# Image-column order in PSUM, whole tiles per bank, and another order of work at both ends of a group-norm and depthwise-convolution kernel

## The chip, the cores and the metric

The kernel runs on one core of one Trainium2 chip. The metric is device time in microseconds (us): the median of the kernel before is 1306.0 us over three runs (1304.9 to 1306.81). One execution was profiled; it took 1306.23 us, and its trace spans 1304.4 us from the first to the last instruction.

## The reference, cut to what matters

```python
# x: (32, 384, 56, 56) float32; depthwise kernels per channel
def dwconv(x, w, pad_h, pad_w):           # feature_group_count = 384
    return conv_general_dilated(x, w, (1, 1), ((pad_h, pad_h), (pad_w, pad_w)), ...)
def _gn(v, G=32, eps=1e-5):               # mean and variance over 12 channels x 56 x 56, per image
    return (g - mean(g)) / sqrt(var(g) + eps)
h = _gn(x)
out = dwconv(h, w77, 3, 3) + dwconv(h, w53, 2, 1) + dwconv(h, w35, 1, 2) \
    + dwconv(dwconv(h, w7w, 0, 3), w7h, 3, 0) + dwconv(dwconv(h, w5w, 0, 2), w5h, 2, 0) + bias
return x + out
```

All seven kernels fold into one 7 by 7 kernel and one bias per channel.

## The kernel before, in words

The 128 partitions are 32 images times 4 quarters of an image. A quarter has 14 rows of 56 columns (`ROWS`, `W`), and with three halo rows above and below 20 rows (`IR`). A group is 12 channels (`CG`), a chunk is 4 (`CHUNK`); there are 32 groups, 384 channels in all.

For each channel the normalised image is cut into nine tiles of 6 columns by 20 rows (120 values) and a rest of 2 columns. TensorE turns every tile by a float32 transpose, so that the 120 values stand on partitions (`transpose`, L711 and L714). ScalarE writes the float16 high part `xT` from PSUM (`high`, L464), VectorE the low part `xL` (`low`, L603). Then `convolve` (L742, L746, L753) multiplies each turned tile, as the stationary operand, by a band matrix, as the moving operand: the taps of this channel, spread so that one tile of 6 columns gives its share of up to 12 output columns by 14 rows. It does so three times: high part by high and low taps (L742), low part by high taps (L753); the rest takes one matmul (L746). The sums grow in two PSUM banks, `cps[:, 0]` and `cps[:, 1]`.

Before the change bank 0 holds output columns 29 to 55 and bank 1 columns 0 to 28, row by row: element (row r, column w) of a bank is at 27 r + w or 29 r + w. The fifth tile reaches into both banks, so that it takes two matmuls of 6 columns where the others take one. A moving operand is read as 14 rows of up to 12 adjacent float16 values, and its output is written as 14 pieces of up to 12 adjacent float32 values.

VectorE multiplies bank 0 by the channel's scale and adds it to x (`first_half`, L610). For bank 1 ScalarE writes the scaled result to SBUF as `y` (`second_half`, L470), and GpSimd adds it to x (L432). The sums are stored from there, a chunk at a time.

In step i of a group TensorE transposes channel i+2 and then convolves channel i. A bank is taken again once its reader is done (`first_done`, `y_ready`). VectorE does in a step: `first_half` of i, one to three pieces of the statistics of the next two groups (L575), `low` of i+2. ScalarE does: `second_half` of i, `normalise` of i+4 (L457), `high` of i+3. GpSimd does: its share of `normalise` (L363), now and then the rest columns and the halo rows, and the sum of i. Each engine works strictly in this written order.

SyncE's queue issues all loads of x (eight chunks ahead, in a ring of three groups), the stores, and for each chunk the bands of the next group: `load_band` from `taps_strip`, `load_bias`, `load_rest` from `rest_strip`. A band has 120 partitions (and 2 for the bias), each a window of 14 x 96 = 1344 float16 values; a rest band has 14 x 24 = 336 values on each of 120 partitions.

At the start GpSimd zeroes halos and strips; VectorE zeroes halos, does the first chunk's statistics, folds the weights (L617 to L646), and does the rest of the statistics. ScalarE's queue loads the ten small weights, saves the strips to DRAM, waits until they are saved, loads the first group's bands, and only then takes the square root for the first group's norm (L451). At the end the last chunk is stored whole, by SyncE, in four DMAs.

Of the kernel before, what the change touches and what calls it, by code (L numbers as in the profile page):

```python
# [5 lines left out]
def bass_groupnorm_dwconv_kernel(nc: bass.Bass, x, w77, b77, w53, b53, w35, b35, w7w, w7h, w5w, w5h, out):  # L6
# [20 lines left out]
    TW = 6  # L27
# [17 lines left out]
    LINE = CHUNK * 2 * OW  # L45
    RLINE = CHUNK * (RW + 1)
    RECORD = IR * LINE
    RUN = ROWS * LINE
    RRECORD = 3 * REST * IR * RLINE
    RRUN = ROWS * RLINE  # L50
    SPLIT = 29
    HALVES = ((SPLIT, W), (0, SPLIT))
# [10 lines left out]
    LATE = 2  # L63
    N_EARLY = 16

# [21 lines left out]
    with ctx:  # L87
# [7 lines left out]
        with ExitStack() as early:  # L95
# [19 lines left out]
            strip = sb_early("strip", [NB, IR, CHUNK, 2, OW], fp16)  # L115
            rstrip = sb_early("rstrip", [NB, 3, REST, IR, CHUNK, RW + 1], fp16)
            bstrip = sb_early("bstrip", [NB, 2, ROWS, CHUNK, 2, OW], fp16)
        y = sb("y", [P, 2, ROWS * SPLIT], fp32)
        z = sb("z", [P, 2, ZP], fp32)
        xL = sb("xL", [P, 3, NT * P], fp16)  # L120
# [5 lines left out]
        band = sb("band", [P, NCH, ROWS, CHUNK, 2, OW], fp16)  # L126
        rband = sb("rband", [P, NCH, ROWS, CHUNK, RW + 1], fp16)
# [48 lines left out]
        above_zeroed = sem("above_zeroed")  # L176
        below_zeroed = sem("below_zeroed")
        warm_set = sem("warm_set")
        outside_ready = sem("outside_ready")
# [10 lines left out]
        pad_ready = sem("pad_ready")  # L190
        z_ready = sem("z_ready")
# [58 lines left out]
        ZERO_PARTS = [(0, 0, CHUNK), (0, CHUNK, CG)] + [(j, 0, CG) for j in range(1, XRING)]  # L250

        def zeroed_part(e):
            return 1 if e == 0 else e // NCH + 2
# [13 lines left out]
        def load_rest(eng, g, k):  # L267
            dst = rband[0:KR, k, :, :, :].rearrange("p r c w -> p (r c w)")
            eng.dma_start(dst, bass.AP(rest_strip.tensor, (g * NCH + k) * RRECORD,
                                      [[RLINE, KR], [1, RRUN]])).then_inc(band_loaded[k], 16)  # L270

        @block.sync
        def _(sp):
# [9 lines left out]
            def store(g, slot, k):  # L283
                for q in range(Q):
                    dst = bass.AP(out.tensor, (g * CG + k * CHUNK) * H * W + q * PIX,
                                  [[C * H * W, B], [H * W, CHUNK], [1, PIX]])
                    sp.dma_start(dst, xin[q::Q, slot, k * CHUNK:(k + 1) * CHUNK, HALO:HALO + PIX]).then_inc(x_stored[k], 16)

            for e in range(AHEAD):
                part = zeroed_part(e)  # L290
                sp.wait_ge(above_zeroed, part)
                sp.wait_ge(below_zeroed, part)
                load(e // NCH, e // NCH, e % NCH)

            def steps(g):
                for k in range(NCH):
# [3 lines left out]
                    wait(sp, first_done, g * CG + (k + 1) * CHUNK)  # L300
                    wait(sp, sum_done, g * CG + (k + 1) * CHUNK)
                    store(g, g % XRING, k)
# [13 lines left out]
            for k in range(NCH):  # L316
                sp.wait_ge(x_stored[k], GROUPS * (16 * Q))

        @block.gpsimd
        def _(pool):  # L320
            for part, (j, i0, i1) in enumerate(ZERO_PARTS):
                nc.gpsimd.memset(xin[:, j, i0:i1, 0:HALO], 0.0).then_inc(above_zeroed, 1)
# [5 lines left out]
            nc.gpsimd.memset(strip[:, :, :, :, :], 0.0).then_inc(strip_zeroed, 1)  # L328
            nc.gpsimd.memset(rstrip[:, :, :, :, :, :], 0.0).then_inc(rstrip_zeroed, 1)
            nc.gpsimd.memset(bstrip[:, :, :, :, :, :], 0.0).then_inc(bstrip_zeroed, 1)  # L330
# [12 lines left out]
            pool.wait_ge(rstrip_zeroed, 1)  # L343
            pool.wait_ge(strip_ready, 1)
            for part, kind in enumerate((0, 1, 0)):
                for w in range(REST):
                    taps = strip[:, IR - TAPS:, :, kind, OW - TAPS + PAD - w:]
                    filled = nc.gpsimd.tensor_copy(rstrip[:, part, w, IR - TAPS:, :, 0:TAPS - PAD + w], taps)
            filled.then_inc(rstrip_ready, 1)

# [7 lines left out]
            def normalise_last(g, i):  # L358
                n = g * CG + i
                pool.wait_ge(pad_ready, (g * NCH + (i // CHUNK + 1)) * 2)  # L360
# [5 lines left out]
            def rest_high(g, k):  # L366

                chunk = g * NCH + k
                pool.wait_ge(pad_ready, (chunk + 1) * 2)
# [32 lines left out]

            pool.wait_ge(outside_ready, 1)
# [4 lines left out]
            pads(0, 0, 1)  # L408
            wait_saved(pool)
# [11 lines left out]
            def steps(g):  # L421
                late = 1 if g == 0 else 0
                for i in range(CG):
# [6 lines left out]
                    pool.wait_ge(y_ready, n + 1)  # L430
                    xs = x_half(g % XRING, i, 1)
                    nc.gpsimd.tensor_tensor(xs, xs, y[:, i % 2, :].rearrange("p (r w) -> p r w", w=SPLIT), ALU.add).then_inc(sum_done, 1)  # L432
# [15 lines left out]
        def _(act):  # L448
# [4 lines left out]
            def normalise(g, i):  # L453
                n = g * CG + i
                act.wait_ge(pad_ready, (g * NCH + (i // CHUNK + 1)) * 2)
# [10 lines left out]
            def second_half(g, i):  # L466
# [3 lines left out]
                nc.scalar.activation(y[:, i % 2, :].rearrange("p (r w) -> p r w", w=SPLIT), c_half(1), ACT.Identity,  # L470
# [47 lines left out]
            for i in range(4):  # L518
                normalise(0, i)
                if i >= 2:  # L520
                    high(0, i - 2)
# [289 lines left out]
```

## Time and profile before

| | |
|---|---|
| median of three runs | 1306.0 us |
| profiled execution, its span | 1306.23 us, 1304.4 us |
| PE (matmul) busy | 1249.1 us, 96% of the span, 15808 matmuls |
| DVE (VectorE) busy | 1152.8 us, 88% |
| ACT (ScalarE) busy | 1007.8 us, 77% |
| POOL (GpSimd) busy | 987.8 us, 76% |
| DMA | 401.44 MB, mean 308 GB/s |

Busy time is the sum of the time in which an engine works on an instruction. Matmuls overlap each other: the mean time of one, from its start until its result is written, is longer than the distance to the next. The chain of waits follows the work back from the last instruction and gives each engine the share of the span in which the end hung on it.

### The profile page before, as it was taken

Reading aid. Unit: us, or ns where it says so; the run is one execution under the profiler, and the core shown is the slowest. Engines: PE = TensorE matmul, PEld = TensorE weight load, DVE = VectorE, ACT = ScalarE, POOL = GpSimd, SP = SyncE. Lnnn points to the kernel's source line nnn. Section 1 sums busy time; section 2 is a strip of 40 time slices with the busy share of each in tenths; the row PEclk is TensorE's granted clock in tenths of the full one; section 3 lists DMA queues with packets and bytes.
Section 4 is the critical chain, followed back from the end, with each engine's and each line's share of the span. In section 5 each row is a group of like instructions: output and inputs, shape, how many; then the busy total and the mean of one; then the engine's idle time right before and its main releaser. Section 6 shows DMA issues by size and latency. Waiting matters only on the chain.

```text
span 1304.4 us, 39642 instructions
## 1 busy us (share of the span) xinstructions
PE 1249.1 (96%) x15808; PEld 1244.4 (95%) x15808; DVE 1152.8 (88%) x1731; ACT 1007.8 (77%) x1190; POOL 987.8 (76%) x1464
## 2 busy tenths in 40 slices
PE   0599999999999999999999999999999999999997
PEld 0599999999999999999999999999999999999997
DVE  8599999999999999999999999989999989999854
ACT  0478888888888888888888888888888888888885
POOL 5577777777777777777777777877777777777774
PEclk9999999999999999999999999999999999999999
DMA  9779898989898889899898889898989898989543
GB/s 360 255 282 321 321 324 319 328 317 324 318 325 322 324 318 320 320 324 318 322 320 319 322 318 328 314 325 316 327 315 329 317 324 319 324 318 328 189 151 149
DMA packets 138411, 401.44 MB, mean 308 GB/s; under 512 B 16082, under 2 KB 27827, under 8 KB 138228
## 3 DMA queue, kind: packets, MB, share of 16 engines
q1 hardware_dynamic: 135609, 395.88, 84.1%
q10 hardware_dynamic: 2619, 3.03, 0.7%
q8 instruction: 126, 2.06, 0.6%
q14 instruction: 57, 0.47, 0.1%
HBM read 243.27 MB, written 155.58 MB: 306 GB/s over the span
## 4 chain that ended last, share of the span: by engine, by line
PE 95%; DVE 2%; DMA 1%; ACT 1%; issue 0%; ACTq 0%; POOL 0%; POOLq 0%; DVEq 0%
PE cps L742 42%; PE tps L714 29%; PE cps L753 21%; PE tps L711 2%; PE cps L746 1%; DMA rest_strip<-rstrip 1%; PE cps L761 0%; DVE same L559 0%; DVE xin L552 0%; DVE bns L575 0%; ACT z L457 0%; POOL xin L355 0%; ACT bstrip L494 0%; ACTq L259 0%; DVE xL L603 0%
## 5 line engine op out<-in xcount | busy, mean ns | idle before, releaser
L742 PE MATMUL cps<-band,xT 122*128 122x168 f16 (+3 forms) x7680 | 672.7, 238 | 0.0
L432 POOL TENSOR_TENSOR xin<-xin,y 128x406 f32<-128x406 f32 x384 | 377.9, 984 | 254.9 <-ACT y L470 254.9
L742 PEld LDWEIGHTS cps<-band,xT 122*128 122x128 f16 x7680 | 565.7, 101 | 0.0
L603 DVE TENSOR_TENSOR xL<-tps,xT 120x1152 f16<-120x1152 f32 x384 | 514.9, 1341 | 4.3 <-ACT xT L464 4.3
L464 ACT ACTIVATE xT<-tps 120x1280 f16<-120x1280 f32 x384 | 470.1, 1224 | 3.6 <-PE tps L711 3.6
L714 PE MATMUL tps<-ident,z 128*120 128x128 f32 x3456 | 444.7, 274 | 16.2 <-ACT z L457 14.4
L470 ACT ACTIVATE y<-cps,chan 128x406 f32<-128x406 f32 x384 | 230.6, 600 | 244.0 <-PE cps L753 244.0
L753 PE MATMUL cps<-band,xL 122*128 122x168 f16 (+3 forms) x3840 | 400.1, 237 | 0.0
L714 PEld LDWEIGHTS tps<-ident,z 128*120 128x120 f32 x3456 | 379.4, 138 | 20.8 <-ACT z L457 16.8
L575 DVE BATCH_NORM_STATS2 bns<-xin 128x6 f32<-128x448 f32 x672 | 386.0, 612 | 0.0
L457 ACT ACTIVATE z<-xin,norm 128x720 f32<-128x720 f32 x384 | 377.1, 982 | 5.4 <-POOL xin L355 3.9
L610 DVE SCALAR_TENSOR_TENSOR xin<-cps,chan,xin 128x378 f32<-128x378 f32 x384 | 233.3, 608 | 121.6 <-PE cps L753 121.5
L753 PEld LDWEIGHTS cps<-band,xL 122*128 122x128 f16 x3840 | 278.1, 102 | 0.0
L363 POOL TENSOR_SCALAR z<-xin,norm 128x360 f32<-128x360 f32 x384 | 248.4, 647 | 8.8 <-PE tps L711 2.5
L355 POOL TENSOR_SCALAR xin<-xin,inside,norm 128x672 f32<-128x672 f32 x192 | 174.0, 907 | 0.2
L711 PE MATMUL tps<-ident,zr 128*120 128x128 f16 x384 | 84.4, 220 | 0.0
L746 PE MATMUL cps<-rband,xT 120*128 120x70 f16 x384 | 81.8, 213 | 0.0
L373 POOL TENSOR_SCALAR zf<-xin,norm 128x160 f32<-128x160 f32 x96 | 60.7, 632 | 0.0
L378 POOL CAST zr<-zf 128x320 f16<-128x320 f32 x96 | 43.4, 452 | 12.6
L711 PEld LDWEIGHTS tps<-ident,zr 128*120 128x120 f16 x384 | 51.3, 134 | 0.0
L384 POOL TENSOR_TENSOR zr<-zf,zr 128x160 f16<-128x160 f32 x96 | 47.2, 491 | 0.1
L761 PE MATMUL cps<-spread,same 128*128 128x12 f32 x64 | 11.7, 257 | 31.1 <-DVE spread L583 31.1
(69 smaller groups left out, 219.8 us busy)
## 6 DMA issues: line engine op xcount, KB each, us to landing
out_dram<-xin SPq DMA_DIRECT2D x384, 392.0 KB, 4.0
xin<-in_x_dram SPq DMA_DIRECT2D x192, 560.0 KB, 6.3
xin<-in_x_dram SPq DMA_DIRECT2D x192, 476.0 KB, 6.7
band<-taps_strip SPq DMA_DIRECT2D x93, 315.0 KB
rband<-rest_strip SPq DMA_DIRECT2D x93, 78.8 KB
band<-bias_strip SPq DMA_DIRECT2D x93, 5.2 KB
band<-taps_strip ACTq DMA_DIRECT2D x3, 315.0 KB
rest_strip<-rstrip ACTq DMA_DIRECT2D x1, 540.0 KB
```

The costliest lines, as they stand in the source:

```text
L355: nc.gpsimd.tensor_scalar(rows, rows, inside[:, side:side + 1], norm[:, g % XRING, 2 + side:3 + side], ALU.mult, ALU.add).then_inc(pad_rea ...
L363: nc.gpsimd.tensor_scalar(z_tiles(n, NT_ACT, NT), x_tiles(g % XRING, i, NT_ACT, NT), norm[:, g % XRING, 0:1], norm[:, g % XRING, 1:2], ALU ...
L432: nc.gpsimd.tensor_tensor(xs, xs, y[:, i % 2, :].rearrange("p (r w) -> p r w", w=SPLIT), ALU.add).then_inc(sum_done, 1)
L457: nc.scalar.activation(z_tiles(n, 0, NT_ACT), x_tiles(g % XRING, i, 0, NT_ACT), ACT.Identity, bias=norm[:, g % XRING, 1:2], scale=norm[:, ...
L464: nc.scalar.activation(xT[0:KP, i % 3, :], tps[0:KP, i % 2, 0:(NT + 1) * P], ACT.Copy).then_inc(hi_ready, 1)
L470: nc.scalar.activation(y[:, i % 2, :].rearrange("p (r w) -> p r w", w=SPLIT), c_half(1), ACT.Identity, scale=chan[:, n:n + 1]).then_inc(y_ ...
L575: return nc.vector.bn_stats(bns[:, s, :], xin[:, g % XRING, k * CHUNK:(k + 1) * CHUNK, at:at + STAT])
L603: nc.vector.tensor_tensor(xL[0:KP, i % 3, :], tps[0:KP, i % 2, 0:NT * P], xT[0:KP, i % 3, 0:NT * P], ALU.subtract).then_inc(lo_ready, 1)
L610: nc.vector.scalar_tensor_tensor(out=xs, in0=c_half(0), scalar=chan[:, n:n + 1], in1=xs, op0=ALU.mult, op1=ALU.add).then_inc(first_done, 1)
L714: nc.tensor.transpose(tps[0:KP, i % 2, t * P:(t + 1) * P], z[:, i % 2, t * KP:(t + 1) * KP], ident[:, :])
L742: nc.tensor.matmul(dst[:, :, col:col + cols], xT[0:KB, i % 3, t * P:(t + 1) * P], mats[part][:, :, off:off + cols], start=(t, part) == (sp ...
L753: last = nc.tensor.matmul(dst[:, :, col:col + cols], xL[0:KB, i % 3, t * P:(t + 1) * P], mats[0][:, :, off:off + cols], start=False, stop= ...
```

## The change

Four things change together.

1. The order in PSUM. A bank holds its outputs column by column: element (row r, column w) is at 14 w + r. The strips, and so the bands, are laid out the same way: for each column, channel and part a line of 20 values (`IR`), of which a matmul reads 14. A moving operand is then up to 12 pieces of 14 adjacent values, and its output one piece of up to 168 adjacent values. A band's window is 12 x 160 = 1920 values, a rest band's 5 x 80 = 400.
2. Whole tiles. The first four tiles go to bank 0 (columns 29 to 55), the other five whole to bank 1 (columns 0 to 34, 490 values of its 512). Columns 29 to 34 get a share from each bank; the sum of bank 1 on GpSimd therefore waits for `first_half` too.
3. The start. VectorE folds the weights before any statistics. ScalarE zeroes the bias strip, makes `same`, `outside` and `inside` (before on GpSimd and VectorE), and one of the first halos. SyncE's queue loads two of the small weights, and the first group's bands after six chunks of x. The third channel's transposes come after the first convolution.
4. The end. The last chunk is stored in three pieces; for the last channel VectorE adds both banks, and its store is split over two queues.

```diff
-    LINE = CHUNK * 2 * OW
-    RLINE = CHUNK * (RW + 1)
-    RUN = ROWS * LINE
-    SPLIT = 29
-    HALVES = ((SPLIT, W), (0, SPLIT))
+    LINE = CHUNK * 2 * IR
+    RLINE = CHUNK * IR
+    RUN = OW * LINE
+    RWINDOW = RW * RLINE
+    NT_FIRST = 4
+    HALVES = ((W - NT_FIRST * TW - PAD, W), (0, W - NT_FIRST * TW + PAD))
+    BANDS_AT = 6
+    N_SMALL = 8
+    LAST_PIECES = ((0, 2), (2, 3), (3, 4))
...
         def c_half(h):
-            c0, c1 = HALVES[h]
-            return cps[:, h, 0:ROWS * (c1 - c0)].rearrange("p (r w) -> p r w", w=c1 - c0)
+            return cps[:, h, 0:ROWS * WIDTHS[h]].rearrange("p (w r) -> p r w", r=ROWS)
...
         def load_band(eng, g, k):
-                                      [[LINE, IR], [1, TW], [1, RUN]])).then_inc(band_loaded[k], 16)
+                                      [[1, IR], [LINE, TW], [1, RUN]])).then_inc(band_loaded[k], 16)
...
         # sync
             for e in range(AHEAD):
+                if e == BANDS_AT:
+                    wait_saved(sp)
+                    sp.dma_start(chan[:, :], ...).then_inc(chan_loaded, 16)
+                    for k in range(NCH):
+                        load_band(sp, 0, k)
+                        load_bias(sp, 0, k)
+                        load_rest(sp, 0, k)
+                wait_zeroed(sp, e)
                 load(e // NCH, e // NCH, e % NCH)
...
         # gpsimd, sum of bank 1
-                    pool.wait_ge(y_ready, n + 1)
+                    if n < LAST:
+                        pool.wait_ge(first_done, n + 1)
+                        pool.wait_ge(y_ready, n + 1)
...
         # scalar, start
-            act.wait_ge(strip_saved, 32)
-            load_band(act, 0, 0)
...
-            wait_saved(act)
-            load_bias(act, 0, 0)
...
             standard_deviation(0)
+            act.wait_ge(norm_ready, 1)
+            rows = xin[:, 0, 0:CHUNK, HALO + PIX:SLOT]
+            nc.scalar.activation(rows, rows, ACT.Identity, bias=norm[:, 0, 3:4], scale=inside[:, 1:2]).then_inc(pad_first, 1)
...
         # vector
-            for s in range(PER):
-                statistics(0, s)
             dve.wait_ge(weights_loaded, 160)
...
-            for s in range(PER, NSTAT):
+            for s in range(NSTAT):
                 last = statistics(0, s)
...
+                if n == LAST:
+                    dve.wait_ge(half_done[1], n + 1)
+                    dve.wait_ge(first_done, n + 1)
+                    xs = x_half(g % XRING, i, 1)
+                    nc.vector.scalar_tensor_tensor(out=xs, in0=c_half(1), scalar=chan[:, n:n + 1], in1=xs,
+                                                   op0=ALU.mult, op1=ALU.add).then_inc(first_done, 1)
...
         # tensor
             for t in range(NT):
+                h = 0 if t < NT_FIRST else 1
                 reach = W - (t + 1) * TW - PAD
-                for h, (c0, c1) in enumerate(HALVES):
-                    a, b = max(reach, c0), min(reach + OW, c1)
-                    if a < b:
-                        spans[h].append((t, a - c0, b - a, a - reach))
+                a, b = max(reach, 0), min(reach + OW, W)
+                spans[h].append((t, a - HALVES[h][0], b - a, a - reach))
...
-                            nc.tensor.matmul(dst[:, :, col:col + cols], xT[0:KB, i % 3, t * P:(t + 1) * P],
-                                             mats[part][:, :, off:off + cols], start=..., stop=False, ...)
+                            nc.tensor.matmul(dst[:, col:col + cols, :], xT[0:KB, i % 3, t * P:(t + 1) * P],
+                                             mats[part][:, off:off + cols, :], start=..., stop=False, ...)
...
             def steps(g):
                     g2, i2, there = later(g, i, 2)
-                    if there:
+                    ahead = there and (g, i) != (0, 0)
+                    if ahead:
                         transpose(g2, i2)
...
                     convolve(g, i, i - late == SPREAD_AT and not last_group(g))
+                    if there and not ahead:
+                        transpose(g2, i2)
```

## Rows read from the trace of the kernel before

**Rows 1.** The page's chain that ended last: shares of the span by engine.

```profile
PE 95%; DVE 2%; DMA 1%; ACT 1%; issue 0%; ACTq 0%; POOL 0%; POOLq 0%; DVEq 0%
```

**Rows 2.** Busy time by stretch: span, PE, PEld, DVE, ACT, POOL, PEclk, DMA share, GB/s.

```profile
100.00:489.00 389.00, 389.00 (x4944) 387.80 (x4942) 355.05 (x531) 313.84 (x371) 303.16 (x450) 1.00 0.90 321
```

**Rows 3.** Groups by form in 100:489: count, busy us, mean ns, idle before.

```profile
L603 DVE TENSOR_TENSOR xL<-tps,xT 120x1152 f16<-120x1152 f32 x120 | 160.8, 1340 | 0.0
...
L464 ACT ACTIVATE xT<-tps 120x1280 f16<-120x1280 f32 x120 | 146.9, 1224 | 0.0
...
L432 POOL TENSOR_TENSOR xin<-xin,y 128x406 f32<-128x406 f32 x120 | 118.1, 984 | 76.2 <-ACT y L470 76.2
...
L363 POOL TENSOR_SCALAR z<-xin,norm 128x360 f32<-128x360 f32 x120 | 77.6, 646 | 2.0
L610 DVE SCALAR_TENSOR_TENSOR xin<-cps,chan,xin 128x378 f32<-128x378 f32 x120 | 72.9, 608 | 32.6 <-PE cps L753 32.6
L470 ACT ACTIVATE y<-cps,chan 128x406 f32<-128x406 f32 x121 | 72.7, 601 | 75.8 <-PE cps L753 75.8
...
L373 POOL TENSOR_SCALAR zf<-xin,norm 128x160 f32<-128x160 f32 x30 | 19.0, 633 | 0.0
```

**Rows 4.** Timeline of PE in 700:704: start us, us, line, count of matmuls.

```profile
700.21 0.22 PE L711 MATMUL tps<-ident,zr 128*120 128x128 f16 x1
700.26 0.87 PE L742 MATMUL cps<-band,xT 122*128 122x126 f16 x10
700.96 0.52 PE L753 MATMUL cps<-band,xL 122*128 122x126 f16 x5
701.31 0.89 PE L742 MATMUL cps<-band,xT 122*128 122x84 f16 x10
...
702.43 1.15 PE L714 MATMUL tps<-ident,z 128*120 128x128 f32 x9
```

**Rows 5.** PE's groups by form, whole span: count, busy us, mean ns of one.

```profile
L742 PE MATMUL cps<-band,xT 122*128 122x168 f16 x4608 | 489.8, 245 | 0.0
...
L742 PE MATMUL cps<-band,xT 122*128 122x84 f16 x1536 | 200.3, 214 | 0.0
...
L742 PE MATMUL cps<-band,xT 122*128 122x154 f16 x768 | 124.1, 244 | 0.0
L742 PE MATMUL cps<-band,xT 122*128 122x126 f16 x768 | 115.0, 233 | 0.0
```

**Rows 6.** DMA issues by line: count, KB each, us to landing.

```profile
out_dram<-xin SPq DMA_DIRECT2D x384, 392.0 KB, 4.0
```

**Rows 7.** Timeline of the start, 0:60: start us, us, engine, line, operation.

```profile
1.65 37.62 SPq L280 DMA_DIRECT2D xin<-in_x_dram  x32
...
7.26 0.29 DVE L557 TENSOR_REDUCE image<-ident 128x32 f32<-128x128 f32 x1
7.46 0.37 DVE L558 TENSOR_REDUCE quarter<-ident 128x4 f32<-128x128 f32 x1
...
16.93 0.37 DVE L617 TENSOR_TENSOR outer<-k7h,k7w 96x196 f32<-96x196 f32 x1
...
22.53 7.45 DVE L575 BATCH_NORM_STATS2 bns<-xin 128x6 f32<-128x448 f32 x14
...
39.35 0.20 ACT L451 ACTIVATE root<-tmp 128x1 f32<-128x1 f32 x1 [14.31 <-issue]
...
50.58 2.15 PE L714 MATMUL tps<-ident,z 128*120 128x128 f32 x9 [1.79 <-DVE xL L603]
...
52.62 1.43 PE L742 MATMUL cps<-band,xT 122*128 122x126 f16 x10
```

**Rows 8.** The chain of waits in order of time, a piece of the start.

```profile
25.95 9.30 DMA rest_strip<-rstrip
```

**Rows 9.** Timeline of the end, 1275:1305: PE's last matmuls, POOL's last sum.

```profile
1295.87 0.52 PE L753 MATMUL cps<-band,xL 122*128 122x84 f16 x5
...
1297.11 0.98 POOL L432 TENSOR_TENSOR xin<-xin,y 128x406 f32<-128x406 f32 x1 [1.18 <-ACT y L470]
```

More of the change, by code:

```diff
@@ L281, in load @@
                                  src).then_inc(x_loaded[slot][k], 16)
[L283 to L287, printed above, removed]
-            for e in range(AHEAD):
-                part = zeroed_part(e)
-                sp.wait_ge(above_zeroed, part)
-                sp.wait_ge(below_zeroed, part)
+            for dst, src, n in small[N_SMALL:]:
+                load_small(sp, dst, src, n)
+            for e in range(AHEAD):
+                if e == BANDS_AT:
+                    wait_saved(sp)
+                    sp.dma_start(chan[:, :], bass.AP(chan_dram.tensor, 0, [[0, P], [1, C]])).then_inc(chan_loaded, 16)
+                    for k in range(NCH):
[3 more added lines that the diff above has]
+                wait_zeroed(sp, e)
                 load(e // NCH, e // NCH, e % NCH)
@@ L299, in steps @@
                         load_band(sp, g + 1, k)
-                    wait(sp, first_done, g * CG + (k + 1) * CHUNK)
+                    if last_group(g) and k == NCH - 1:
+                        for i0, i1 in LAST_PIECES:
+                            n = g * CG + k * CHUNK + i1 - 1
+                            if n < LAST:
+                                sp.wait_ge(sum_done, n + 1)
+                                store(sp, g, k, i0, i1)
+                            else:
+                                sp.wait_ge(first_done, LAST + 2)
+                                store(sp, g, k, i0, i1, range(Q // 2))
+                        continue
                     wait(sp, sum_done, g * CG + (k + 1) * CHUNK)
-                    store(g, g % XRING, k)
+                    store(sp, g, k)
                     ahead = k + AHEAD
@@ L316, in _ @@
             for k in range(NCH):
-                sp.wait_ge(x_stored[k], GROUPS * (16 * Q))
+                more = len(LAST_PIECES) - 1 if k == NCH - 1 else 0
+                sp.wait_ge(x_stored[k], (GROUPS + more) * (16 * Q))
         @block.gpsimd
         def _(pool):
-            for part, (j, i0, i1) in enumerate(ZERO_PARTS):
-                nc.gpsimd.memset(xin[:, j, i0:i1, 0:HALO], 0.0).then_inc(above_zeroed, 1)
+            for part, (i0, i1) in enumerate(FIRST_ZEROS):
+                nc.gpsimd.memset(xin[:, 0, i0:i1, 0:HALO], 0.0).then_inc(above_zeroed, 1)
                 if part == 0:
@@ L341, in _ @@
                                   ones_at[CONST_AT:P, 1:2].unsqueeze(2).to_broadcast([P - CONST_AT, 3, P])).then_inc(const_ready, 1)
[L343 to L349, printed above, removed]
             def pads(g, k, side):
@@ L477, in _ @@
-            for dst, src, n in small:
-                act.dma_start(dst, bass.AP(src.tensor, 0, [[CHUNK * n, NB], [1, CHUNK * n]])).then_inc(weights_loaded, 16)
+            for dst, src, n in small[:N_SMALL]:
+                load_small(act, dst, src, n)
             act.wait_ge(warm_set, 1)
             nc.scalar.activation(warm[:, 1:2], warm[:, 0:1], ACT.Sqrt)
+            act.wait_ge(strip_zeroed, 1)
+            nc.scalar.activation(bstrip[:, :, :, :, :, :].rearrange("p x r c a w -> p (x r c a w)"),
+                                 strip[:, 0, 0, 0, 0:1].to_broadcast([NB, 2 * RUN]), ACT.Copy).then_inc(bstrip_zeroed, 1)
@@ L540, in _ @@
                 steps(g)
+            act.wait_ge(first_done, LAST + 2)
+            store(act, GROUPS - 1, NCH - 1, *LAST_PIECES[-1], range(Q // 2, Q))
         @block.vector
@@ L638, in _ @@
             dve.wait_ge(strip_zeroed, 1)
-            hi, lo = [strip[:, IR - TAPS:, :, part, OW - TAPS:].rearrange("p a c b -> p c a b") for part in range(2)]
+            hi, lo = [strip[:, OW - TAPS:, :, part, IR - TAPS:].rearrange("p b c a -> p c a b") for part in range(2)]
             scaled = kabs[:, :, :].rearrange("p c (a b) -> p c a b", b=TAPS)
```

166 lines of the change are left out of this document (97 added, 69 removed).

## The prediction

> **What bounds the kernel now.** I read the chain of waits first: 95% of the span hangs on PE [rows 1]. The stretch from 100 to 489 us, which holds ten whole groups, says that this is no average over different stages: PE is busy in all of its 389.00 us, at a granted clock of 1.00, the 2.4 GHz level [rows 2]. The groups in that stretch count 120 channels (each writes `xL` once) [rows 3], so a channel takes 389/120 = 3.24 us. The same rows give what the others need for a channel: DVE 355.05/120 = 2.96 us, ACT 313.84/120 = 2.62, POOL 303.16/120 = 2.53, and the DMA engines 0.90 x 3.24 = 2.92 [rows 2]. So PE sets the pace, but DVE and the DMA stand only 0.3 us behind it. Whatever PE saves beyond that is not seen. The reader should hold on to this: the idle times in front of DVE's, ACT's and POOL's work all name PE, or the `y` that comes from it [rows 3].
>
> **PE in the steady part.** The timeline shows a channel's 31 convolving matmuls: ten and five for bank 0 from 700.26 to 701.31, sixteen for bank 1 until 702.43, 2.17 us in all [rows 4]. The groups by form give differences: a matmul of 168 outputs means 245 ns, one of 154 means 244, one of 126 233, one of 84 214 [rows 5]. With x the distance that a 168 takes up, the first ten (two of 126, six of 168, two of 84) are 10x - 86 = 700 ns, so x = 78.5; a 126 takes 66.5, an 84 47.5. a 154 takes 77.5, near enough 78. The other kind of matmul in the timeline, 128 outputs in one piece, lets the next start after 0.05 us [rows 4]; 128/2.4 GHz is 53.3, so about 55. At that rate 168 would be 55 + 40/2.4 = 71.7, not 78.5: fourteen short pieces cost 6.8 ns more than one long one, 0.49 ns a piece. Where this arises, in reading the moving rows or in writing PSUM at row starts 27 or 29 elements apart, no row tells.
>
> The change takes away three matmuls in 31 (six of 84 become three of 168) and makes the output one piece. Three cases:
> - The cost is on the written side and goes: 126, 168 and 154 become 54, 71.7 and 66, so 3 x (54 + 7 x 71.7 + 66) = 1866 ns against 3 x (66.5 + 6 x 78.5 + 78 + 95) = 2132. PE saves 0.27 us, and needs 2.98 for a channel.
> - It is on the read side and stays 0.49 ns a piece, with 9, 12 and 11 pieces: 58.4, 77.5, 71.4, sum 2017. PE saves 0.115, and needs 3.13.
> - Nothing is saved but the split: 3 x (95 - 78.5) = 0.05, and PE needs 3.19.
> I take the first, because pieces of 11 cost as much as pieces of 12 (244 against 245 ns [rows 5]) although fewer values are read: that looks like pairs falling on alternating row starts in the output. Below it nothing suggests a loss on PE.
>
> **DVE in the steady part.** `first_half` reads 378 values of bank 0 that now lie 14 apart, where they were adjacent. No row shows a strided read of PSUM. From below it costs nothing, and a gain has no reason: DVE takes 0.946 ns a value whichever of the two big operations one compares ((1340 - 608)/(1152 - 378)), about one value a cycle, with rows of 27 or of 1152 [rows 3]. The nearest row with a stride is a reduction at the start: 128 values read 4 apart take 0.37 us, the same 128 read in order 0.29 [rows 7], 0.625 ns a value more, thus 0.24 us for `first_half`. The far end is GpSimd's: 160 scattered values take 633 ns where 360 in runs take 646 [rows 3], over twice as long a value; doubled on DVE this is 0.36 us. I take nothing, since the reduction ran from SBUF and beside GpSimd's memsets; both ends go into the range. So DVE needs 2.96.
>
> The Trainium skill weighs here from both sides. "VectorE: DVE Perf Modes", section "Mode 1× (REGULAR) — the baseline", says that this mode makes no assumptions and works with odd strides and PSUM operands at one result a cycle; by that DVE stays at 2.96. "Advanced Engine Details and Errata", section "Memory Cachelines", says that PSUM has lines of two float32 values and that every two consecutive elements should be adjacent for the best throughput; that speaks against this change, whose readers take one value from each line. The reduction's 0.37 against 0.29 us leans to the second, in SBUF; no row here shows PSUM.
>
> **ACT, POOL, DMA.** ACT's `y` grows from 406 to 490 values: at (1224 - 600)/(1280 - 406) = 0.71 ns that is 0.06 us [rows 3], hidden in its 75.8/120 = 0.63 us of waiting; even doubled by the stride (0.35 more) ACT needs 3.03. POOL's sum grows by 84 x 984/406 ns = 0.20 us, hidden in its 0.63; without that cover it would be 0.2 a channel. Its new wait for `first_done` holds up its share of `normalise` and the halos behind it, but `first_half` ends before the second bank is done while DVE keeps up. The bands grow: 576 values more on 122 partitions and 64 on 120, 156 KB a chunk or 39 KB a channel, beside 321 GB/s x 3.24 us = 1040 KB [rows 2]. At equal time per byte DMA goes from 2.92 to 3.03 us. Longer packets may make it a little less. DMA is thus the highest of the three floors (2.96, 2.98, 3.03), and nothing has slack. Three parties that wait for each other don't all run full; I add 0.04 and take 3.07 us for a channel (bounds 3.0 and 3.4).
>
> **Start.** Before, the first convolution begins at 52.62 us [rows 7]. The folding of the weights (16.93 to 22.53) stood behind the zeroing of the halos and seven pieces of statistics. It now starts when the weights are there, say 13; all 21 pieces (7.45/14 = 0.53 each) then end at 13 + 5.6 + 11.2 = 29.8, as before. The gain comes behind that: the root waited until 39.35 because ACT's queue stood for the saved strips, 9.30 us of which is the rest strip's landing [rows 8]; now it can run at about 32. From root to convolution 13.3 us passed, of which the third channel's transposes (2.15 and a wait of 1.79 [rows 7]) now come later and one halo (0.9) goes beside. That gives 32 + 13.3 - 3.9 - 0.9 = 40.5. The bands come into SyncE's queue after 24 of the 32 loads of x (37.62/32 = 1.18 us each), so at 31, and land behind these. I take 42 (bounds 38 and 50), some 10.5 us saved. ACT's added work (3840 zeros at 0.71 ns, 2.7 us, and small ones) lies before the folding ends, where ACT has nothing else; past 19 us it would hold up the strips.
>
> **End.** PE's last matmul ended at 1296.39, POOL's last sum at 1298.09 [rows 9], the span at 1304.4: 8.0 us from PE to the end. Now DVE adds the last 490 values itself (0.608 + 112 x 0.95 ns, 0.75), and a quarter of the bytes goes out over two queues; a store lands in 4.0 us under load [rows 6], so with the issue about 3.5. I take 4.3 (bounds 3 and 6).
>
> **The sum.** 42 + 384 x 3.07 + 4.3 = 1225 us of span; the profiled execution took 1306.23 for a span of 1304.4, so 1.8 lie around it, and its time is within 0.3 of the median. Forecast 1227 us.
>
> **Rivals.**
> - PE's pieces cost on the read side: PE needs 3.13, say 3.14 with the little that DVE takes. 42 + 1206 + 6.1 = 1254. For it: the cost per piece fits both sides; against: 154 like 168.
> - DVE pays the reduction's stride: 2.96 + 0.24 = 3.20, and it sets the pace: 42 + 1229 + 6.1 = 1277. The rule on lines of two values in the Trainium skill would be one way to this.
> - Slower: DVE takes two cycles for each value 14 apart, 0.36 us more in `first_half`. DVE at 3.32 becomes the bound, PE waits for `first_done`, and 42 + 1275 + 6.1 = 1323. The start and the end give back 14 us, 0.037 a channel, so this decides from 0.32 us more on that one instruction. GpSimd's row speaks for it, DVE's reduction (0.24) falls short.
> - The change doesn't speed up anything but the ends: the bands queue behind x, DMA saturates with the longer windows at 3.15 a channel, loads come late: 46 + 1210 + 6.1 = 1262. For it: 0.90 busy now; against: loads run eight chunks ahead.
>
> **Chances.** Forecast 0.40 (its own range 1195 to 1245), read side 0.15, DVE at 3.20 0.22, DVE at 3.32 0.16, DMA 0.07. The range 1195 to 1300 holds the first, second, third and last but for edges, 0.8. About 0.2% is what a measurement of this kernel can tell from no change; between the third and the slow case there is 0.03 for "same", the rest of the slow case is slower: faster 0.80, same 0.03, slower 0.17.
>
> **What would show it.** In steady groups: a channel in 3.05 to 3.1 us, 28 convolving matmuls, those of 168 about 72 ns apart (78 says read side), their mean near 238 ns. `first_half` at 608 ns (850 or 970 is a rival). PE no longer at 389 of 389: idle before it with DVE or a DMA as releaser. DMA share at 0.96 or more. The first convolution near 42, the root near 32. The prediction is wrong if PE is still full and a channel takes over 3.15, or if `first_half` is over 0.75 us.

## The result and the profile after

The changed kernel takes 1271.6 us (median of four executions, 1264.9 to 1273.3) against 1306.1 before: a ratio of 0.9727, 95% interval 0.9691 to 0.9763. The forecast was 1227. The direction was right, and of 79 us forecast 34.5 came.

The chain of waits of the profiled execution (1273.3 us, span 1271.5), which answers to [rows 1]:

```profile
PE 33%; DMA 33%; SPq 26%; DVE 5%; issue 2%; ACTq 0%; ACT 0%; POOL 0%; POOLq 0%
```

PE held 95% before; now 59%, three fifths of the span, hang on transfers and on SyncE's queue (SPq). Two stretches, columns as in [rows 2]:

```profile
137.00:362.00 225.00, 225.00 (x2804) 225.00 (x2803) 213.65 (x326) 197.15 (x228) 196.26 (x275) 1.00 0.96 350
500.00:1100.00 600.00, 579.85 (x7130) 571.14 (x7129) 543.19 (x829) 500.97 (x577) 498.66 (x699) 1.00 0.94 337
```

These are two kernels in one. In the first stretch PE is full, a chunk takes 12.25 us (the band loads' issues are 12.2 to 12.4 apart), which is 3.06 for a channel, and the DMA share is 0.96, just as forecast (3.07, 0.96). In the second, PE is idle for 20 us of the 600. The groups by form of 500:1100 count 187 channels, so a channel takes 3.21 us, a chunk 12.85. The same view, answering to [rows 3]:

```profile
L800 PEld LDWEIGHTS cps<-band,xT 122*128 122x128 f16 x3366 | 253.8, 98 | 28.9 <-DMA rband<-rest_strip 28.9
L658 DVE TENSOR_TENSOR xL<-tps,xT 120x1152 f16<-120x1152 f32 x187 | 250.8, 1341 | 0.0
L486 POOL TENSOR_TENSOR xin<-xin,y 128x490 f32<-128x490 f32 x187 | 213.3, 1140 | 86.4 <-ACT y L525 84.6
L630 DVE BATCH_NORM_STATS2 bns<-xin 128x6 f32<-128x448 f32 x327 | 190.8, 615 | 37.3 <-DMA xin<-in_x_dram 37.3
L525 ACT ACTIVATE y<-cps,chan 128x490 f32<-128x490 f32 x187 | 125.3, 670 | 99.4 <-PE cps L811 99.4
L665 DVE SCALAR_TENSOR_TENSOR xin<-cps,chan,xin 128x378 f32<-128x378 f32 x187 | 113.6, 607 | 14.1 <-PE cps L811 5.0
```

`first_half` (L665) takes 607 ns (608 before), VectorE's `xL` 1341 (1340 before). What is new are two waits on transfers: PE for the rest bands, VectorE for x.

How the one stretch turns into the other is seen in the time from issue to landing of x loads. These are the loads of a chunk's first and last quarter (issues by line, in 100:150, 300:350 and 600:650):

```profile
xin<-in_x_dram SPq DMA_DIRECT2D x8, 476.0 KB, 6.6
...
xin<-in_x_dram SPq DMA_DIRECT2D x8, 476.0 KB, 9.3
...
xin<-in_x_dram SPq DMA_DIRECT2D x8, 476.0 KB, 9.5
```

The loads of the two middle quarters (560 KB) go only from 6.4 to 6.8 and 6.6 us. All four of a chunk share one semaphore, and the view takes its steps in order, so what lands late is put down to the last of them.

SyncE's own waits show it too (137:362, then 500:1100: us in total, times, longest; L291 issues the band load):

```profile
SPq L291 <- PE cps L811: 41.1, 19, 2.6
...
SPq L291 <- PE cps L811: 57.6, 23, 2.9
```

In the first stretch the queue waits for PE about once a chunk, 2.2 us each time. Transfers fall behind there (6.6 to 9.3 us), and nobody waits for them yet. In the second, with 47 chunks, it waits 23 times only; from some 395 us on it is late itself. The 62 chunks from there to the last loads, each 0.6 us longer, make 37 us.

PE's timeline of one channel in the first stretch, and its groups by form over the whole span, answering to [rows 4, 5]:

```profile
300.21 0.75 PE L800 MATMUL cps<-band,xT 122*128 122x126 f16 x8
300.79 0.44 PE L811 MATMUL cps<-band,xL 122*128 122x126 f16 x4
301.07 0.92 PE L800 MATMUL cps<-band,xT 122*128 122x168 f16 x10
301.82 0.20 PE L804 MATMUL cps<-rband,xT 120*128 120x70 f16 x1
301.86 0.52 PE L811 MATMUL cps<-band,xL 122*128 122x168 f16 x5
```

```profile
L800 PE MATMUL cps<-band,xT 122*128 122x168 f16 x5376 | 542.0, 241 | 0.0
...
L811 PE MATMUL cps<-band,xL 122*128 122x168 f16 x2688 | 321.5, 236 | 0.0
```

The 28 convolving matmuls take 2.01 us, from 300.21 until the transposes begin at 302.22; 31 took 2.17 before [rows 4]. The start and the end, answering to [rows 7, 9]:

```profile
31.63 0.92 SPq L291 DMA_DIRECT2D band<-taps_strip  x1
31.74 0.20 ACT L506 ACTIVATE root<-tmp 128x1 f32<-128x1 f32 x1 [9.84 <-DVE tmp L649]
...
38.30 1.24 ACT L519 ACTIVATE xT<-tps 120x1280 f16<-120x1280 f32 x1 [1.49 <-PE tps L770]
...
46.60 1.23 PE L800 MATMUL cps<-band,xT 122*128 122x126 f16 x8 [6.72 <-DMA rband<-rest_strip]
...
1264.89 0.52 PE L811 MATMUL cps<-band,xL 122*128 122x168 f16 x5
1265.46 0.73 DVE L671 SCALAR_TENSOR_TENSOR xin<-cps,chan,xin 128x490 f32<-128x490 f32 x1 [0.63 <-PE cps L811]
1266.22 1.19 ACTq L308 DMA_DIRECT2D out_dram<-xin  x2
```

The root comes at 31.74 (forecast 32), the first convolution at 46.60 (forecast 42), held up 6.7 us by the first bands. From PE's last matmul (1265.41) to the end are 6.1 us (forecast 4.3, before 8.0).

### The profile page after: what moved, and what is told of

Read it like the earlier page. It is cut to its first block, busy times and chain, and to the rows that moved or that the text cites. A ratio compares the mean times of both kernels' runs of the same rounds, so it can differ in the third digit from the quotient of the medians.

```text
span 1271.5 us, 37631 instructions
## 1 busy us (share of the span) xinstructions
PE 1194.0 (94%) x14656; PEld 1180.1 (93%) x14656; DVE 1129.2 (89%) x1726; ACT 1037.6 (82%) x1195; POOL 1042.2 (82%) x1463
## 4 chain that ended last, share of the span: by engine, by line
PE 33%; DMA 33%; SPq 26%; DVE 5%; issue 2%; ACTq 0%; ACT 0%; POOL 0%; POOLq 0%
DMA rband<-rest_strip 30%; PE cps L800 16%; SPq L308 15%; PE tps L773 9%; SPq L318 8%; PE cps L811 7%; DVE xL L658 2%; DVE bns L630 2%; SPq L291 1%; SPq L296 1%; DMA xin<-in_x_dram 1%; DMA bias_strip<-bstrip 1%; DVE xin L665 1%; DMA bia<-in_L_conv_b_dram 1%; PE tps L770 1%
## 5 line engine op out<-in xcount | busy, mean ns | idle before, releaser
L800 PE MATMUL cps<-band,xT 122*128 122x168 f16 (+2 forms) x6912 | 642.8, 238 | 32.5 <-DMA rband<-rest_strip 31.9
L486 POOL TENSOR_TENSOR xin<-xin,y 128x490 f32<-128x490 f32 x383 | 436.9, 1141 | 167.6 <-ACT y L525 159.4
L800 PEld LDWEIGHTS cps<-band,xT 122*128 122x128 f16 x6912 | 524.0, 98 | 44.8 <-DMA rband<-rest_strip 44.4
L525 ACT ACTIVATE y<-cps,chan 128x490 f32<-128x490 f32 x383 | 256.7, 670 | 185.5 <-PE cps L811 185.5
L773 PEld LDWEIGHTS tps<-ident,z 128*120 128x120 f32 x3456 | 374.5, 138 | 9.3 <-ACT z L512 7.1
L811 PE MATMUL cps<-band,xL 122*128 122x168 f16 (+2 forms) x3456 | 368.5, 233 | 0.0
L665 DVE SCALAR_TENSOR_TENSOR xin<-cps,chan,xin 128x378 f32<-128x378 f32 x384 | 233.3, 608 | 52.9 <-PE cps L811 32.3
L811 PEld LDWEIGHTS cps<-band,xL 122*128 122x128 f16 x3456 | 255.2, 99 | 0.0
L804 PE MATMUL cps<-rband,xT 120*128 120x70 f16 x384 | 77.1, 201 | 0.0
```

Source lines behind the costliest of these rows:

```text
L665: nc.vector.scalar_tensor_tensor(out=xs, in0=c_half(0), scalar=chan[:, n:n + 1], in1=xs, op0=ALU.mult, op1=ALU.add).then_inc(first_done, 1)
L773: nc.tensor.transpose(tps[0:KP, i % 2, t * P:(t + 1) * P], z[:, i % 2, t * KP:(t + 1) * KP], ident[:, :])
L800: nc.tensor.matmul(dst[:, col:col + cols, :], xT[0:KB, i % 3, t * P:(t + 1) * P], mats[part][:, off:off + cols, :], start=(t, part) == (sp ...
L811: last = nc.tensor.matmul(dst[:, col:col + cols, :], xL[0:KB, i % 3, t * P:(t + 1) * P], mats[0][:, off:off + cols, :], start=False, stop= ...
```

## What the trace says of how many engines a load uses

A load tells that it has landed by raising a semaphore by 16. An x load does it in 16 steps, which the trace records one by one. The three loads of a chunk's bands share one semaphore, for which the kernel waits until it stands 48 higher, yet the trace has far fewer steps per chunk (counted between 200 and 1100 us). The first number of each sum is one step per load that carries what is missing to 16:

```
kernel                          steps   as: loads + band + bias + rest
before                          30      3 + 10 + 2 + 15
after                           21      3 + 10 + 2 + 6
after, no bias loads            18      2 + 10 + 0 + 6
after, no rest loads            14      2 + 10 + 2 + 0
after, rest row by row          25      3 + 10 + 2 + 10
after, band as one pattern      26      3 + 15 + 2 + 6
```

So a rest load was carried by 15 engines before, and is carried by six after: its source pattern began with one run of 120 lines, and begins now with six windows. The band's begins with 20 rows and stays on ten. The Trainium skill has this rule ("DMA: Bandwidth & Descriptors", section "Why a DMA increments its semaphore by 16 and not by 1"): a transfer runs on the largest number of engines up to 16 that divides the slowest dimension of both patterns, and only these post a step. The counts agree with it in all six kernels; the prediction didn't use it.

Theory FEW: the longer band windows and the rest's six engines both load the same few engines, and the fullest one sets the pace. Its rivals: BYTES (all 16 together are full, as the prediction's sum has it) and QUEUE (SyncE's own order and waits).

The steps of the x loads speak for FEW before any experiment. A chunk's four loads take 64 steps, four from each engine. Their times after the first issue (medians over the chunks, us):

```
kernel after, issued in   chunks   60th   last four                steps after 12 us
100:200                   8        9.5    9.8, 10.0, 10.4, 10.8    none
250:300                   4        10.9   12.1, 12.8, 13.4, 14.1   3 or 4
500:1050                  43       11.1   13.0, 14.3, 15.7, 16.8   4 in 39 of 43 chunks
```

Late in the run most steps come as soon after the issue as at its start; the last four come 3 to 6 us later, 1.1 to 1.4 us apart. One late step for each load is what a single engine of the 16 would leave that lags while the others don't. Which one it is, the trace doesn't tell.

## Experiments

Each edit is made to the changed kernel, if nothing else is said; the diffs are cut to the lines that matter.

**Band loads cut to 1344 values** from the second group on; the rest of each band keeps the first group's numbers.

```diff
-            eng.dma_start(dst, bass.AP(taps_strip.tensor, (g * NCH + k) * RECORD,
-                                      [[1, IR], [LINE, TW], [1, RUN]])).then_inc(band_loaded[k], 16)
+            run = RUN if g == 0 else 1344
+            eng.dma_start(dst[:, 0:run], bass.AP(taps_strip.tensor, (g * NCH + k) * RECORD,
+                                      [[1, IR], [LINE, TW], [1, run]])).then_inc(band_loaded[k], 16)
```

> From the second group on each band load brings 1344 of the 1920 values of a window (the rest of the band keeps the first group's numbers), 138 KB of some 4290 KB a chunk less; everything else as after. Theory FEW (the band, rest and bias loads lie on a few of the 16 DMA engines, the fullest of these sets the pace from 395 us on): the band's packets fall from about 190 to 130 ns, twelve of them on each of ten engines, 0.7 us a chunk where 0.6 are missing; the pitch goes back to PE's 12.25 us a chunk throughout, 1232 to 1238 us. Theory BYTES (all 16 engines together are full): 3.2% fewer bytes in some 65 slow chunks, 12.85 to 12.45, about 1245. Theory QUEUE (SyncE's queue is late by its own order and waits): no change, 1270.

1235.8 us (1235.1 to 1236.5), as FEW has it; BYTES had 1245 and QUEUE 1270. 500:1100, columns as above:

```profile
500.00:1100.00 600.00, 600.00 (x7476) 600.00 (x7475) 569.19 (x869) 525.40 (x604) 523.38 (x733) 1.00 0.94 341
```

The mean DMA share is 0.94, the same as in after, and PE is full. The share alone doesn't tell a stall from none.

**No bias loads** from the second group on, with PE's wait on `band_loaded` counted accordingly.

```diff
-                        load_bias(sp, g + 1, k)
```

> The bias loads are left out from the second group on (two rows of 3840 bytes a chunk, 0.18% of the bytes; the bias of the first group stays). FEW: these two packets lie on two engines that also carry bands and rests; if one of them is the fullest, 0.19 us a chunk goes in some 65 chunks, about 1259 us; if another engine is the fullest, nothing. BYTES: 0.18%, 1.5 us, so 1269 to 1271. QUEUE: one issue less on the queue, up to 5 us, 1266 to 1271.

1256.1 us (1251.5 to 1261.4), 15.5 us less for 0.18% of the bytes. BYTES allows 1.5 of them. This is the run that hurts it most. One engine still lags: four of the 64 steps of x come after 12 us in 42 of 43 chunks of 500:1050.

**No rest loads**, likewise.

```diff
-                        load_rest(sp, g + 1, k)
```

> The rest loads are left out from the second group on (120 rows of 800 bytes a chunk, 96 KB, 2.2% of the bytes; the first group's rest bands stay). FEW: twenty packets of 40 ns go from each of six engines, 0.8 us a chunk, more than the 0.6 that are missing: pitch 12.25 throughout, 1232 to 1238 us. BYTES: 120 x 40 ns over 16 engines is 0.3 us a chunk in 65 chunks, about 1252. QUEUE: one issue less, up to 10 us, 1262 to 1270.

1236.3 us (1235.6 to 1236.9). 500:1100, columns as above:

```profile
500.00:1100.00 600.00, 600.00 (x7477) 600.00 (x7475) 569.33 (x870) 525.05 (x604) 523.26 (x734) 1.00 0.94 345
```

PE is full again, and the engines together move 345 GB/s, more than the 337 at which after was stuck. The last step of a chunk's x loads comes 10.9 us after the first issue (median in 500:1050), against 10.8 at the start of after.

**Shorter stores**, without the last 48 of a channel's 784 values (and the same 48 fewer in the source).

```diff
-                              [[C * H * W, B], [H * W, i1 - i0], [1, PIX]])
+                              [[C * H * W, B], [H * W, i1 - i0], [1, PIX - 48]])
```

> Each store leaves out the last 48 of a channel's 784 values per partition: 98 KB a chunk, as many bytes as the rest loads, but taken evenly from all 16 engines. FEW and BYTES agree: about 32 packets by 8 ns from each engine, 0.25 us a chunk in 65 chunks, about 1255 us. With e3 beside it: by FEW e3 is 15 to 20 us faster than this, by BYTES the two are within 4 us.

1244.0 us is the median, but two executions took 1236, one 1251.6 and one 1261.5. Both theories had 1255, and the gap to the run without rest loads is too unsteady to separate them. Two executions at the time of the runs with PE full suggest that after sits close to the edge, so that a little relief for all engines lifts it over in some executions.

**Band as one pattern.** Same bytes, same packets, only the pattern of the source, so that the windows hold other numbers than the band needs:

```diff
-                                      [[1, IR], [LINE, TW], [1, RUN]])).then_inc(band_loaded[k], 16)
+                                      [[1, KP], [1, RUN]])).then_inc(band_loaded[k], 16)
```

> As after, but a band load reads 120 windows each one element behind the other, one pattern, so the windows hold other numbers than the band needs (the convolution is not the reference's); same bytes, same 122 packets of 3840 bytes, nothing else touched, so z is written as in after. FEW: 15 engines carry 8 packets where ten carried 12; the fullest loses 0.76 us a chunk of the 0.6 missing: pitch 12.25 throughout, 1233 to 1238 us. BYTES: 1270 to 1273.

1235.3 us (1234.7 to 1237.4):

```profile
500.00:1100.00 600.00, 600.00 (x7478) 600.00 (x7477) 569.17 (x868) 525.77 (x605) 523.68 (x733) 1.00 0.98 352
```

This settles it. With every byte of after the engines move 352 GB/s at a share of 0.98, PE never waits for them, and SyncE's queue waits for PE again:

```profile
SPq L291 <- PE cps L811: 133.7, 49, 3.1
```

The packets themselves didn't get cheaper: those of 3840 bytes took 204.5 ns on average between 500 and 1100 us, against 192.2 in after. So the 0.94 of after was not a ceiling for all 16 engines, but the mean over one that lags and others with time to spare. The x loads land late here as well (100:150, then 600:650):

```profile
xin<-in_x_dram SPq DMA_DIRECT2D x8, 476.0 KB, 6.7
...
xin<-in_x_dram SPq DMA_DIRECT2D x8, 476.0 KB, 9.5
```

Six to twelve of a chunk's 64 steps come after 12 us, not four: the lateness is shared, and it stays inside the queue's lead.

**Rest row by row.** The rest's partitions in the order row, part, column; `zf` and `zr` follow:

```diff
-                                      [[RWINDOW, 3 * REST], [1, IR], [1, RWINDOW]])).then_inc(band_loaded[k], 16)
+                                      [[1, IR], [RWINDOW, 3 * REST], [1, RWINDOW]])).then_inc(band_loaded[k], 16)
```

> The whole computation, with the rest's partitions in another order (row by row, six windows each), so that the rest load's pattern starts with 20 rows and not with 6 windows; same bytes, same number of packets. FEW: the 120 packets of 40 ns lie on ten engines (12 each) and no longer on six (20 each); the fullest engine loses 0.32 us of the 0.6 a chunk that were missing: about 1250 us, down to 1236 if that is already enough; the share of landings per rest load in the trace goes from 6 to 10. BYTES and QUEUE: no change, 1268 to 1273. GpSimd's zf now writes two values side by side; if it gets faster or slower by some 0.2 us it stays hidden.

1258.8 us (1244.3 to 1261.1): 12.8 less where BYTES and QUEUE had none, and fewer than the 21 that FEW had. Ten engines still carry the bands.

**Band on 15 engines, the whole computation.** The strips in the order channel, part, column, row, so that 120 windows follow each other by one element (the pattern of the run above); `z` must then be written column by column:

```diff
-            return bass.AP(tiles.tensor, tiles.offset + t1 * KP - 1, [tiles.ap[0], [-KP, t1 - t0], [-TW, IR], [-1, TW]])
+            return bass.AP(tiles.tensor, tiles.offset + t1 * KP - 1, [tiles.ap[0], [-KP, t1 - t0], [-1, IR], [-IR, TW]])
```

> The whole computation, with the strips laid out channel, part, column, row and the tile's partitions column by column, so that a band load is one pattern of 120 windows, each one element behind the other; same bytes, same packets of 3840 bytes. FEW: 15 engines carry 8 packets each where ten carried 12; the fullest loses 4 x 0.19 = 0.76 us a chunk, more than the 0.6 missing: pitch 12.25 us a chunk, 1233 to 1238 us. BYTES and QUEUE: no change, 1268 to 1273. Price of the edit: ACT and GpSimd write z with neighbours 80 bytes apart; if GpSimd then pays for each value what it pays in zf (633 ns for 160, 3.96 ns), z goes from 0.65 to 1.43 us, GpSimd to some 3.5 us a channel, and the kernel to about 1390; the reads of banks at a stride cost nothing, so I take no price.

1299.5 us (1298.6 to 1300.6), a miss. The groups by form in 500:1100:

```profile
L512 ACT ACTIVATE z<-xin,norm 128x720 f32<-128x720 f32 x186 | 435.4, 2341 | 0.0
L519 ACT ACTIVATE xT<-tps 120x1280 f16<-120x1280 f32 x186 | 354.4, 1906 | 0.0
...
L525 ACT ACTIVATE y<-cps,chan 128x490 f32<-128x490 f32 x185 | 235.5, 1273 | 0.0
```

ACT became the bound. Writing `z` 80 bytes apart costs it 2.34 us where after has 0.98; its two other instructions, which write in order, took longer as well. GpSimd's share of `z`, for which the price was feared, went only from 0.65 to 1.02. For the DMA this run tells nothing.

**Outputs row by row**, with whole tiles and the new ends kept; strips, bands and `rest_strip` follow, as before:

```diff
-            return cps[:, h, 0:ROWS * WIDTHS[h]].rearrange("p (w r) -> p r w", r=ROWS)
+            rows = cps[:, h, 0:ROWS * PITCH[h]].rearrange("p (r w) -> p r w", w=PITCH[h])
+            return rows[:, :, AT[h]:AT[h] + WIDTHS[h]]
...
-                                      [[1, IR], [LINE, TW], [1, RUN]])).then_inc(band_loaded[k], 16)
+                                      [[LINE, IR], [1, TW], [1, RUN]])).then_inc(band_loaded[k], 16)
```

> The whole computation: whole tiles, new start and new end as after, but outputs row by row in the banks (rows 27 and 35 apart) and bands in lines of 12, 1344 values a window, as before. Theory ORDER (writing short pieces costs PE, as the prediction said): matmuls of 168 outputs are 78 ns apart again, mean 245; a channel takes 3.19 to 3.21 us on PE, which is full, and the DMA has room: 46.6 + 384 x 3.2 + 6.1 = 1281 us. Theory SPLIT (keeping the tiles whole is all that helped PE): about 72 ns, pitch 3.06, 1235 us.

1277.7 us (1277.3 to 1278.4). ORDER is right. **The same with even rows**, against the run just shown:

```diff
-    PITCH = WIDTHS
-    AT = (0, 0)
+    PITCH = (28, 36)
+    AT = (0, 1)
```

> The kernel of the run beside it (outputs row by row, narrow bands), but with rows 28 and 36 apart in the banks and the second bank's columns moved by one, so that every piece of 12 starts at an even element. Theory EVEN (a piece costs because it starts in the middle of a pair of values): 168 outputs about 72 ns apart, pitch 3.05 to 3.07, DMA share as before, 1233 to 1238 us. Theory PIECE (each piece of 12 costs, wherever it starts): as the run beside it, 1281 us.

1223.0 us (1222.7 to 1224.0). PE's timeline, first rows 27 and 35 apart, then 28 and 36:

```profile
703.18 0.77 PE L802 MATMUL cps<-band,xT 122*128 122x126 f16 x8
703.78 0.47 PE L813 MATMUL cps<-band,xL 122*128 122x126 f16 x4
704.08 0.95 PE L802 MATMUL cps<-band,xT 122*128 122x168 f16 x10
704.87 0.22 PE L806 MATMUL cps<-rband,xT 120*128 120x70 f16 x1
```

```profile
702.10 0.72 PE L802 MATMUL cps<-band,xT 122*128 122x126 f16 x8
702.66 0.44 PE L813 MATMUL cps<-band,xL 122*128 122x126 f16 x4
702.94 0.89 PE L802 MATMUL cps<-band,xT 122*128 122x168 f16 x10
703.67 0.22 PE L806 MATMUL cps<-rband,xT 120*128 120x70 f16 x1
```

The twelve matmuls of bank 0 take 0.90 us, then 0.84 (0.86 in after); the ten of the second bank 0.79, then 0.73. Fourteen pieces of 12 cost nothing as long as each starts at an even element. Pieces of 11 and 9 values at the edges do cost: their matmuls (154 and 126 outputs, L802) start 72.4 and 64.7 ns before the next, where after has 67.7 and 59.5 (means in 150:360). The Trainium skill ("Advanced Engine Details and Errata", section "Memory Cachelines") says that PSUM has lines of two float32 values and wants every two consecutive elements adjacent: for the writes of matmuls the trace agrees; its sentence that any pattern with gaps slows matmuls significantly does not fit the pieces of 12 in even rows.

**Columns 15 apart in bank 0**, in after, one execution.

```diff
-                    dst = cps[:, h, 0:ROWS * WIDTHS[h]].rearrange("p (w r) -> p w r", r=ROWS)
+                    dst = cps[:, h, 0:PITCH[h] * WIDTHS[h]].rearrange("p (w r) -> p w r", r=PITCH[h])[:, :, 0:ROWS]
```

with `PITCH = (ROWS + 1, ROWS)`, and `c_half` likewise.

> After, with the columns of the first bank 15 apart and not 14 (whole computation; the second bank stays as it is), so that every other piece of 14 starts at an odd element. Theory EVEN: in the first bank a matmul of 168 outputs takes about 72 + 12 x 0.49 = 78 ns from start to start, in the second 72 as before; the twelve matmuls of the first bank take some 0.92 us where they took 0.86. Theory GAP (that pieces are apart at all costs something, odd or even) says the same here, but not for the run with rows 28 and 36 apart. Neither expects a change of over 0.07 us a channel; the time stays 1265 to 1285, by the DMA.

1269.3 us. Bank 0's twelve take 0.88 us here, 0.888 by the median of the channels in 150:360 (0.855 in after):

```profile
302.71 0.76 PE L801 MATMUL cps<-band,xT 122*128 122x126 f16 x8
303.31 0.46 PE L812 MATMUL cps<-band,xL 122*128 122x126 f16 x4
303.59 0.63 PE L801 MATMUL cps<-band,xT 122*128 122x168 f16 x6
```

The sign is EVEN's, the size about half of it (0.03 us where 0.06 was expected). Odd starts cost less here than at 27 and 35; why stays open.

**Earlier bands**, on the even rows, with 4 and with 5:

```diff
-    BANDS_AT = 6
+    BANDS_AT = 4
```

> The whole computation: rows 28 and 36 apart in the banks and narrow bands (1223 us), with the first group's bands in SyncE's queue after four chunks of x and not six. In the run without it the first transposes end at 39 us and the first convolution waits for the bands until about 46. Theory WAIT (the bands' landing sets the start): the saves land sooner beside 16 than beside 24 loads, the bands are there by 36, the first convolution begins at 40 to 41, 5 us less: 1218. Rival LATE X (chunks four to eight of x come 5 us later and the first group's statistics and tiles wait for them): 1223 to 1226.

> As the run beside it, with the bands after five chunks of x: WAIT says 2 to 4 us less than 1223, LATE X no gain.

1218.1 us (1217.9 to 1218.3) with four, 1215.5 (1215.2 to 1216.1) with five. With six the first convolution stood at 44.26, with five it begins at 38.95 and waits for nothing:

```profile
44.26 1.26 PE L802 MATMUL cps<-band,xT 122*128 122x126 f16 x8 [4.84 <-DMA rband<-rest_strip]
```

```profile
38.95 1.11 PE L802 MATMUL cps<-band,xT 122*128 122x126 f16 x8
```

WAIT is right. Of the 7.5 us that five chunks save against six, 5.3 lie before the first convolution. Some 1.4 more lie in it: with six PE has stood idle for 4.84 us, the granted clock in 44.26:48.01 is 0.50, the 1.2 GHz level, and the convolution takes 3.75 us up to the next transposes; with five there is no such wait, the clock in 38.95:41.34 is 1.00, and it takes 2.39. With four it begins at 39.79, and VectorE then stands 1.88 us for x, which is LATE X setting in; so five is the better place. This kernel, even rows with the bands after five chunks, is the fastest of all: 0.9308 of before (0.9293 to 0.9324), 56 us under after, with PE full in 600 of 600 us and the narrow bands of before.

## Why the prediction was wrong

**The step that failed** is the DMA's term: "At equal time per byte DMA goes from 2.92 to 3.03 us", and with it the 3.07 for a channel. It took the share in [rows 2], a mean over 16 engines, for the load of each. The bytes that the change adds fall on a few, and the rest now lies on six where it lay on 15. Measured: 3.21 us a channel from 395 us on, 3.17 over the whole run (1271.5 - 46.6 - 6.1 over 384). That is 0.10 a channel over the forecast, 40 of the 46 us that the span is longer than forecast. Shown by the bias run (0.18% of the bytes, 15.5 us) and by the band as one pattern (no byte less, 36 us). That the same engines carry the three loads is inferred from these and from the steps of x, of which one engine's share comes late; the trace doesn't number the engines. Neither of the prediction's two signs of being wrong came (PE full at over 3.15 us a channel, `first_half` over 0.75 us): it had none for transfers that hold PE up.

**The case that came** was the last rival, priced at 1262 with a chance of 0.07: "the bands queue behind x, DMA saturates". Its size was near (3.15, first convolution at 46, end 6.1), but that is luck, as it had 16 full engines for a cause. Its argument against, that loads run eight chunks ahead, only delays the loss: the lead hid it until some 395 us.

**PE, right with a size off.** The written-side case was right: the even rows prove it by a second way. Of the 0.27 us saved per channel 0.18 were there (3.24 to 3.06). The matmuls that alternate between a band's two parts (L800) are slower than those with one (L811): in bank 0 eight take 0.583 us from start to start where twice four take 0.546 (medians of the channels between 150 and 360 us). With a band's lines 40 bytes apart and not 320 (the 15-engine kernel) it is 0.550 and 0.546, and with the narrow bands of the even rows 0.563 and 0.560, so the price seems to lie in how the bands are read. No run took this apart. For the forecast it changed little: with the transfers in step (short bands, no rest, one pattern) the kernel takes 1235 to 1236 us, and PE's 3.06 is the pace, where 3.07 was taken. That these two agree is luck: the 3.07 was DMA's 3.03 and 0.04 on top, with PE at 2.98.

**DVE, right.** `first_half` at 607 ns: a stride of 14 in a bank costs nothing, and both DVE rivals (0.38 together) fall. The last 490 values took 0.73 us, forecast 0.75. ACT's `y` took 670 ns (forecast 601 + 60), GpSimd's sum 1140 (forecast 1.19 us), both hidden.

**Start, half right.** Folding, statistics and root came as forecast, and so did the bands' issue (31.63, forecast 31); the first convolution missed by 4.6 us, by the bands' landing. From the first band's issue to the first convolution passed 15.0 us (31.63 to 46.60), where the prediction left 11 (31 to 42); the last of it was the landing of the rest bands. The run with five chunks gives 5 us back.

**End.** 6.1 us where 4.3 were taken: from the issue of the last store (1266.22) to the end are 5.3, not 3.5.

## What to carry to other kernels

Before you cost a transfer by its bytes, look at the slowest dimension of both patterns, or count the steps of its semaphore: a load on six or ten engines adds to these alone. A mean DMA share of 0.94 went with a stalled PE in one kernel and with a full one in another. When the queue runs ahead of its users, read a late stretch too, and the landing steps over the run: here four late steps in 64 showed the backlog some 100 us before the first engine waited. A late landing by itself is no stall yet, as the band in one pattern shows. For matmul outputs in pieces of 12, give rows an even pitch and an even first element; contiguity beyond that bought the whole kernel nothing here and cost wide bands.

## What was not expected of the hardware

- One DMA engine of 16 whose steps come up to 6 us late goes with a stall of the whole kernel: 1271.6 us, against 1235.3 with a band's bytes spread over 15 engines and not ten.
- Matmuls into fourteen pieces of 12 outputs: 78 ns apart at starts that alternate between odd and even, about 72 with all starts even; 55 us of the whole run by two constants.
- Reading a bank at a stride of 56 bytes: no price on VectorE (607 ns against 608) or ACT (0.82 ns for each of the 84 values added to `y`, beside the 0.71 taken).
- Writing SBUF at a stride of 80 bytes: ACT from 0.98 to 2.34 us, GpSimd from 0.65 to 1.02, and ACT's next instructions with them (1.22 to 1.91, 0.67 to 1.27). No run tried why.
- Kernels whose fullest DMA engine is at the edge spread over 8 to 25 us between executions (after, no bias, rest row by row, shorter stores); those off it, PE-bound, over 0.4 to 2.7 us.
